# Attention maxima turned into rows on VectorE instead of TensorE, with another order of the first jobs

## The chip, the cores and the metric

One Trainium2 chip, all 8 cores, one program per core, no traffic between cores. The metric is the device time in microseconds of the slowest core. Cores 0 to 3 are one die, 4 to 7 the other.

## The reference, cut to what matters

A gated cross attention followed by a gated mixture of experts, on 32 batches of 56 tokens with 128 features; the context has 1500 rows of 96 features per batch.

```python
x = x + tanh(g_xattn) * attention(layernorm(x), ctx, ctx)      # 16 heads of 8, softmax over 1500 keys
x = x + tanh(g_ffn) * moe(layernorm(x))                        # 8 experts, top 2, hidden 512, exact gelu
# attention: softmax((q Wq + bq)(ctx Wk + bk)^T * 8**-0.5) (ctx Wv + bv), then Wo, bo
```

The softmax is made stable by a maximum per (head, query) over all keys. What bears on this case is how that maximum gets from where it is computed into the row of an operand of the score matmul.

## The kernel before, in words

Each core has 4 batches (b = 0 to 3) of 56 queries. Five engines run their own instruction streams and meet at semaphores. Keys are made in NG = 3 groups of 4 tiles of 125 keys (jobs `key`), values likewise (jobs `value`). A first pass over the scores gives only their maxima: 16 heads times 56 queries are 896 columns, in MT = 7 blocks of 128; for each block and each key group TensorE multiplies in one pass (`max_job`, L1055, matmul L1073, 84 in all) and VectorE reduces 500 columns to one maximum (L788). The blocks form two halves, 0 to 3 and 4 to 6 (n = 0, 1). When a half is complete, VectorE joins the three key groups and negates (`negate_max`, L792, L801).

The negated maxima then stand in column 0 of `neg_max` (128 partitions x 7 blocks x 128 columns, the rest zeros), one query per partition. The score matmul wants them as a row: row 96 (SR) of `q_quad`, against a row of ones in `keys`. The job `("row", b, n)` does it: TensorE multiplies each block by an identity (`row_job`, L1077, L1084, 4 blocks for n = 0, 3 for n = 1, 28 matmuls in all) into the PSUM bank `misc_ps`, and one copy brings row 0 of the result to `q_quad`: by VectorE for b = 0 (`place_row`, L804, L808), by ScalarE for b = 1 to 3 (L651, L657).

The second pass has 96 units u = (b, n, tile), with the tile innermost: two score matmuls (`score_unit`, L1112, L1130), one exponential of 448 columns on ScalarE (L731); six units later 48 small matmuls with the values (jobs `weigh`, L1145). Scores have 3 PSUM banks. A unit with b = 0, n = 0 waits at tiles 0, 4 and 8 for a third of the keys; unit 12, the first with b = 0, n = 1, waits for the whole second half of the keys.

The keys of the score matmul hold three 32-row pieces (high, low, high part) under each other. They are put there by SBUF to SBUF DMAs from the SP queue (`copy_key_rows`, L432, L435), each group after GpSimd has made its low part (`split_low`, L542, L550). For b = 0 these are 18 DMAs of 62.5 KB for the first half, in three thirds, then 6 of 187.5 KB for the second half; then come 12 of 187.5 KB for b = 1. The context of batch 2 is loaded from the ScalarE queue (L722) after the third value job.

The order is written out by hand. `FRONT` (L87) lists the jobs ahead of unit 0, `FRONT_BANKS` (L91) their PSUM banks, and `WORK` (L98) has, for each batch, 24 strings: the jobs that follow each unit (m a maximum, r a row, k a key, v a value, w a weigh, c the rounding of context, h an expert's hidden layer, g a piece of the gate, and single jobs of the output). TensorE, ScalarE and VectorE each walk through the same list and do their part. GpSimd has an order of its own (L563 on): `root` (the inverse root of the layer norm, L490), `value_ones` (L526), `spread_heads` (queries times a head mask, L493, L499), `split_low`, `spread_quads` (L505, L513). `spread_heads(1, 1)` stands at L594, behind the three `split_low` of batch 1 and two small instructions on the key weights; the fourth maximum of batch 1 waits for it.

At the start TensorE runs warm-up passes (`keep_warm`, L1238), transposes the first half of x (L1241), runs one more warm-up, projects the queries, makes key group 0, transposes the second half of x, makes key group 1, and goes into `FRONT`.

Of the kernel before, what the change touches and what calls it, by code (L numbers as in the profile page):

```python
# [48 lines left out]
def gated_xattn_moe(nc, x, ctxT_in, key_in, query_in, later_in, W1, W2, out):  # L49
# [20 lines left out]
    VW = 32  # L70
    VC = 2 * HD + 1
# [19 lines left out]
    FRONT_BANKS = {("key", 0, 0): "pv", ("key", 0, 1): "second", ("key", 0, 2): "pv", ("value", 0, 1): "pv",  # L91
                   ("key", 1, 0): "first", ("key", 1, 1): "pv"}
    WARM, WARM_COLS = 6, 208
# [5 lines left out]
        ("m", "mv", "mm", "mvm", "", "m", "mk", "mmm", "wr", "cm", "", "mmv", "m", "cm", "mckm", "m", "wmm",  # L99
         "k", "m", "mm", "wr", "mm", "m", "k"),  # L100
        ("", "mm", "mwm", "", "mvmm", "", "", "mv", "mc", "c", "mmwrm", "mm", "", "kmc", "", "m", "wm", "m",
         "km", "mm", "", "rmw", "", "k"),
        ("m", "mm", "vmw", "mv", "m", "mm", "r", "wa", "m", "", "d", "mm", "pm", "wm", "", "v", "mm", "", "v",
         "", "wy", "rm", "", "m"),
        ("tm", "ml", "", "w", "mm", "", "m", "mw", "g", "gg", "hr", "h", "g", "w", "g", "h", "", "h", "", "h",
         "", "s", "whb", "h")]
# [5 lines left out]
    with ExitStack() as stack:  # L112
# [62 lines left out]
        neg_max = sb("neg_max", [P, MT, P], F32R)  # L175
        ident_r = sb("ident_r", [P, P], F32R)
# [36 lines left out]
        query_w_loaded = sem("query_w_loaded")  # L213
        later_loaded = sem("later_loaded")
# [13 lines left out]
        ident_ready = sem("ident_ready")  # L228
# [98 lines left out]
        order = [("key", 0, 0), ("key", 0, 1)] + FRONT  # L327
# [12 lines left out]
        def read_of(job):  # L340
# [5 lines left out]
            if job[0] == "row":  # L346
                return rows_placed, 2 * job[1] + job[2] + 1
# [29 lines left out]
        for job in order:  # L377
            if job[0] not in ("max", "query", "select", "weigh", "hidden", "round", "apply", "gate"):
# [16 lines left out]
        def max_banks(b, i):  # L395

            return work_ps[:, max_slot[b, i]:max_slot[b, i] + max_size(b, i), 0:CK]

# [87 lines left out]
        def _(pool):  # L486
# [18 lines left out]
            def spread_quads(b):  # L505
# [6 lines left out]
                for g in range(QUADS):  # L512
                    last = nc.gpsimd.tensor_tensor(  # L513
# [4 lines left out]
                last.then_inc(q_quad_ready, 1)  # L518
# [51 lines left out]
            nc.gpsimd.memset(neg_max[:].bitcast(F32), 0.0).then_inc(neg_zeros_ready, 1)  # L570
# [23 lines left out]
            spread_heads(1, 1)  # L594
# [32 lines left out]
        def _(act):  # L627
            act.dma_start(key_w[:], key_in).then_inc(key_w_loaded, 16)
            act.dma_start(query_w[:], query_in).then_inc(query_w_loaded, 16)
# [21 lines left out]
            def row_job(b, n):  # L651

                first, end = ((0, MH), (MH, MT))[n]
# [55 lines left out]
            for t in range(TILES):  # L709
                act.wait_ge(q_copied[t], 1)  # L710
# [672 lines left out]
```

## Time and profile before

| | us |
|---|---|
| median of 3 runs (lowest to highest) | 134.16 (133.77 to 134.72) |
| the profiled execution, its own time | 134.24 |
| its span on the slowest core (core 3) | 132.4 |
| spans of the 8 cores | 131.5 to 132.4 |
| busy on core 3: TensorE, weight loads, VectorE, ScalarE, GpSimd | 126.3, 110.9, 85.0, 84.6, 54.0 |
| granted TensorE clock | 0.999 to 1.000 |

The span runs from the first to the last instruction of a core; the 1.84 us between span and time lie outside it. Matmuls are pipelined, so a busy TensorE is not TensorE at its peak. In the rows below PE is the matmul, PEld the weight load, DVE VectorE, ACT ScalarE, POOL GpSimd and SPq the DMA queue of SP. A timeline row is: start, length of the stretch, engine, line, operation, output<-inputs, count, and in brackets the idle time ahead of it with what ended it.

### The profile page before, as it was taken

Reading aid. Unit: us, or ns where it says so; the run is one execution under the profiler, and the core shown is the slowest. Engines: PE = TensorE matmul, PEld = TensorE weight load, DVE = VectorE, ACT = ScalarE, POOL = GpSimd, SP = SyncE. Lnnn points to the kernel's source line nnn. Section 1 sums busy time; section 2 is a strip of 40 time slices with the busy share of each in tenths; the row PEclk is TensorE's granted clock in tenths of the full one; section 3 lists DMA queues with packets and bytes.
Section 4 is the critical chain, followed back from the end, with each engine's and each line's share of the span. In section 5 each row is a group of like instructions: output and inputs, shape, how many; then the busy total and the mean of one; then the engine's idle time right before and its main releaser. Section 6 shows DMA issues by size and latency. Waiting matters only on the chain.

```text
span 132.4 us, 3822 instructions; the slowest of 8 cores (131.5 to 132.4 us)
## 1 busy us (share of the span) xinstructions
PE 126.3 (95%) x1508; PEld 110.9 (84%) x1508; DVE 85.0 (64%) x186; ACT 84.6 (64%) x178; POOL 54.0 (41%) x70
## 2 busy tenths in 40 slices
PE   6789999999999999999999999999999899999992
PEld 5547959778888898888888899889999799999992
DVE  5738967888785786857545864769532556666432
ACT  3339669767976689976848858975675780347300
POOL 7348686089898754986490010040000001400000
PEclk9999999999999999999999999999999999999999
DMA  3993459699998279979969988940000000000000
GB/s 85 175 241 74 98 109 255 140 199 234 210 221 188 90 150 199 234 165 242 267 169 207 225 192 194 264 181 5 0 0 5 0 0 5 0 2 17 5 0 17
DMA packets 5632, 16.77 MB, mean 127 GB/s; under 512 B 1327, under 2 KB 2956, under 8 KB 5614
## 3 DMA queue, kind: packets, MB, share of 16 engines
q1 hardware_dynamic: 5214, 15.68, 50.8%
q10 hardware_dynamic: 400, 0.85, 2.4%
q8 instruction: 12, 0.20, 0.6%
q14 instruction: 6, 0.05, 0.1%
HBM read 7.15 MB, written 0.11 MB: 55 GB/s over the span
## 4 chain that ended last, share of the span: by engine, by line
PE 89%; DMA 3%; POOL 3%; DVE 2%; ACT 1%; issue 1%; POOLq 0%
PE work_ps L1130 17%; PE work_ps L1073 15%; PE pv_ps L1145 14%; PE work_ps L1217 11%; PE work_ps L1233 11%; PE misc_ps L1095 7%; DMA x_nat<-x_dram 3%; PE misc_ps L1084 2%; PE pv_ps L1044 2%; PE work_ps L1044 1%; PE misc_ps L1050 1%; PE misc_ps L1053 1%; PE misc_ps L1051 1%; POOL key_l L550 1%; PE misc_ps L1157 1%; DVE xn L778 1%
## 5 line engine op out<-in xcount | busy, mean ns | idle before, releaser
L788 DVE TENSOR_REDUCE part_max<-work_ps 128x1 f32<-128x500 f32 (+1 forms) x78 | 52.4, 713 | 20.6 <-PE work_ps L1073 20.3
L731 ACT ACTIVATE prob_all<-work_ps 125x448 f32<-125x448 f32 x96 | 47.0, 545 | 12.9 <-PE work_ps L1130 12.3
L1130 PE MATMUL work_ps<-q_quad,keys 97*125 97x224 f32 x192 | 34.8, 284 | 0.1
L1130 PEld LDWEIGHTS work_ps<-q_quad,keys 97*125 97x125 f32 x192 | 29.8, 188 | 5.6 <-issue 2.5
L1073 PE MATMUL work_ps<-key_h,q_h 128*128 128x500 f32 x84 | 30.7, 410 | 0.6 <-POOL q_h L499 0.6
L1145 PE MATMUL pv_ps<-prob_all,val_gelu 125*17 125x112 f32 x768 | 21.5, 260 | 0.0
L1145 PEld LDWEIGHTS pv_ps<-prob_all,val_gelu 125*17 125x17 f32 x768 | 17.5, 97 | 2.5 <-ACT prob_all L731 1.1
L550 POOL TENSOR_TENSOR key_l<-key_full,key_h 128x500 fp32r<-128x500 f32 x12 | 15.0, 1256 | 6.6 <-ACT key_full L644 6.0
L1073 PEld LDWEIGHTS work_ps<-key_h,q_h 128*128 128x128 f32 x84 | 14.3, 191 | 2.9 <-issue 1.4
L1217 PE MATMUL work_ps<-x2T,w 128*128 128x112 f32 x128 | 16.4, 275 | 0.0
L1217 PEld LDWEIGHTS work_ps<-x2T,w 128*128 128x128 f32 x128 | 15.3, 192 | 0.2 <-issue 0.2
L490 POOL TENSOR_TENSOR rstd<-var_eps,minus_half 112x1 f32<-112x1 f32 x4 | 2.2, 550 | 31.2 <-DVE var_eps L773 31.2
L1095 PEld LDWEIGHTS misc_ps<-query_w,ctx_gelu 97*125 97x125 f32 x88 | 11.2, 187 | 0.5
L1095 PE MATMUL misc_ps<-query_w,ctx_gelu 97*125 97x128 f32 x88 | 11.6, 272 | 0.0
L925 DVE TENSOR_TENSOR ctx_gelu<-work_ps,later 128x448 f32<-128x448 f32 x8 | 5.0, 623 | 6.9 <-PE work_ps L1217 6.9
L917 DVE SCALAR_TENSOR_TENSOR x_out<-work_ps,gates_all,x_out 112x128 f32<-112x128 f32 x16 | 5.6, 349 | 5.9 <-PE work_ps L1233 5.8
L671 ACT ACTIVATE val_gelu<-misc_ps 125x512 f32<-125x512 f32 x11 | 6.6, 600 | 4.3 <-PE misc_ps L1095 4.0
L560 POOL TENSOR_TENSOR ctx_l<-ctx_gelu,ctx_h 97x500 fp32r<-97x500 f32 x6 | 7.5, 1259 | 3.7 <-ACT ctx_h L666 3.7
L513 POOL TENSOR_TENSOR q_quad<-q_mix,query_w 96x224 fp32r<-96x224 f32 x16 | 8.5, 559 | 1.1 <-ACT q_mix L716 1.1
L523 POOL TENSOR_TENSOR lexp<-euler,logit 112x8 f32<-112x8 f32 x2 | 3.3, 1650 | 12.2 <-DVE logit L867 12.2
L1233 PE MATMUL work_ps<-w,ctx_gelu 128*112 128x128 f32 x64 | 8.0, 274 | 0.1
L538 POOL TENSOR_TENSOR key_h<-key_full,zero 128x500 fp32r<-128x500 f32 x6 | 6.1, 1018 | 3.9 <-ACT key_full L644 3.9
(123 smaller groups left out, 146.4 us busy)
## 6 DMA issues: line engine op xcount, KB each, us to landing
keys<-key_h SPq DMA_DIRECT2D x28, 187.5 KB, 4.0
w<-W_dram SPq DMA_DIRECT2D x8, 512.0 KB, 8.3
keys<-key_l SPq DMA_DIRECT2D x14, 187.5 KB, 4.0
ctx_gelu<-ctxT_dram SPq DMA_DIRECT2D x2, 562.5 KB, 7.2
keys<-key_h SPq DMA_DIRECT2D x12, 62.5 KB, 2.4
ctx_gelu<-ctxT_dram SPq DMA_DIRECT2D x3, 187.5 KB, 5.6
ctx_gelu<-ctxT_dram ACTq DMA_DIRECT2D x1, 562.5 KB, 5.3
keys<-key_l SPq DMA_DIRECT2D x6, 62.5 KB, 2.5
```

Source lines behind the costliest of these rows:

```text
L513: last = nc.gpsimd.tensor_tensor(out=q_quad[b % 2][0:3 * QR, g].rearrange("p (h q) -> p h q", q=NQ), in0=q_mix[:, g:g + 1, tokens].to_broa ...
L550: nc.gpsimd.tensor_tensor(out=key_l[b % 2][:, tiles].rearrange("c t p -> c (t p)"), in0=key_full[:, i % NG], in1=key_h[b % 2][:, tiles].re ...
L560: nc.gpsimd.tensor_tensor(out=ctx_l[:, i % 2], in0=ctxT[b % 2][:, GT * g:GT * g + GT].rearrange("c t p -> c (t p)"), in1=ctx_h[:, i % 2].b ...
L671: nc.scalar.activation(val[b % 2][:, GT * g:GT * g + GT, :, 0:2 * HD], bank_of(("value", b, g))[0:KP].rearrange("k (t p d) -> k t p d", t= ...
L731: nc.scalar.activation(prob_of(u), scores_ps[0:KP, u % SB, 0:HALF], ACT.Exp, scale=SCALE).then_inc(exp_done, 1)
L788: nc.vector.reduce_max(part_max[:, m0:m1, g], max_banks(b, i), AX_X).then_inc(max_reduced, 1)
L1073: last = mm(banks[:, m - m0], q_h[b % 2][:].rearrange("p h q -> p (h q)")[:, m * P:(m + 1) * P], key_h[b % 2][:, GT * g:GT * g + GT], star ...
L1095: last = mm(bank[0:KP, t * D:(t + 1) * D], ctxT[b % 2][:, GT * g + t], wv_rows, start=True, stop=True)
L1130: last = mm(scores_ps[0:KP, u % SB, (g % 2) * QN:(g % 2 + 1) * QN], keys[0:KS, b % 2, g, t], q_quad[b % 2][0:KS, g], start=True, stop=True)
L1145: last = mm(pv_ps[VW * j:VW * j + VC, r * PQ:(r + 1) * PQ], val[b % 2][:, t, J * r + j, :], prob_of(u)[:, j * PQ:(j + 1) * PQ], start=(t = ...
L1217: last = mm(bank[:, sl * TP:(sl + 1) * TP], w1[:, e, sl * P:(sl + 1) * P], x2T[:, t * TP:(t + 1) * TP], start=True, stop=True)
L1233: last = mm(second_bank(k), gelu[t][:, e, sl * TP:(sl + 1) * TP], w2[:, e, sl * D:(sl + 1) * D], start=(sl == 0), stop=(sl == SL - 1))
```

## The change

Rows. `neg_max` becomes 128 x 7 x 32 wide. Behind each `negate_max` VectorE transposes the half in 32x32 blocks into `max_rows`, so that partition 32k of it holds the 32 maxima of the k-th quarter of each block. TensorE's row job, the identity copy `ident_r` (L702) and the use of the bank `misc_ps` for rows are gone. The copy to `q_quad` becomes four copies with SBUF source, one per quarter (128 elements each for n = 0, 96 for n = 1), on the same engines as before.

Front. Key group 0 is made in two halves, the first ahead of x's transpose, the second behind it in place of the warm-up pass there. Value group 0 comes ahead of key group 1, key group 1 and the query projection go behind maxima, the selection of the quads one maximum later. GpSimd computes the second `root` only after the first half of x is normalised, sets `value_ones` later, and does `spread_heads(1, 1)` ahead of the third `split_low` of batch 1. The load of the query weights is cut in two DMAs. `q_quad_ready` counts halves. `WORK` is rewritten; it holds the same jobs.

```diff
+    RB = 32
-    FRONT = [("max", 0, 0), ("query", 1), ("max", 0, 1), ("key", 0, 2), ("max", 0, 2), ("value", 0, 0),
-             ("max", 0, 3), ("select",), ("max", 0, 4), ("value", 0, 1), ("max", 0, 5), ("value", 0, 2),
+    FRONT = [("value", 0, 0), ("max", 0, 0), ("key", 0, 1), ("max", 0, 1), ("query", 1), ("max", 0, 2), ("key", 0, 2),
+             ("max", 0, 3), ("value", 0, 1), ("max", 0, 4), ("select",), ("max", 0, 5), ("value", 0, 2),
              ("key", 1, 0), ("row", 0, 0), ("key", 1, 1)]
-    WARM, WARM_COLS = 6, 208
+    WARM, WARM_COLS = 6, 192
     WORK = [
-        ("m", "mv", "mm", "mvm", "", "m", "mk", "mmm", "wr", "cm", "", "mmv", "m", "cm", "mckm", "m", "wmm",
-         "k", "m", "mm", "wr", "mm", "m", "k"),
+        ("mm", "vmm", "m", "", "vmm", "m", "kmm", "", "", "rw", "mmmcc", "v", "m", "m", "cmk", "mmwm", "",
+         "mm", "k", "m", "mrmw", "mm", "", "mk"),
...
-        neg_max = sb("neg_max", [P, MT, P], F32R)
-        ident_r = sb("ident_r", [P, P], F32R)
+        neg_max = sb("neg_max", [P, MT, RB])
+        max_rows = sb("max_rows", [P, MT, RB])
...
-            for t in range(TILES):
-                root(0, t)
+            root(0, 0)
+            pool.wait_ge(ln_done[0], 1)
+            root(0, 1)
             pool.wait_ge(query_w_loaded, 16)
-            value_ones(0)
-            value_ones(1)
...
             split_low(0, 2)
+            value_ones(0)
+            value_ones(1)
             spread_quads(0)
             spread_heads(1, 0)
-            for g in range(NG):
+            for g in range(2):
                 split_low(1, g)
+            spread_heads(1, 1)
+            split_low(1, 2)
...
-                nc.scalar.activation(q_quad[b % 2][SR:KS].rearrange("p g n -> p (g n)")[:, first * P:end * P],
-                                     misc_ps[0:KS - SR, 0:(end - first) * P], ACT.Copy).then_inc(rows_placed, 1)
+                for k in range(P // RB):
+                    last = nc.scalar.activation(row_place(b, n, k), row_block(n, k), ACT.Copy)
+                last.then_inc(rows_placed, 1)
...
                 nc.vector.tensor_reduce(neg_max[:, first:end, 0], part_max[:, first:end], AX_X, ALU.max, negate=True
                                         ).then_inc(neg_max_ready, 1)
+                dve.wait_ge(neg_max_ready, 2 * b + n + 1)
+                if b >= 1:
+                    dve.wait_ge(rows_placed, 2 * b + n - 1)
+                nc.vector.transpose(max_rows[:, first:end].rearrange("p m c -> p (m c)"),
+                                    neg_max[:, first:end].rearrange("p m c -> p (m c)")).then_inc(max_transposed, 1)
...
+            def first_key_half(n):
+
+                half = slice(n * GT // 2, (n + 1) * GT // 2)
+                if n == 0:
+                    claim(("key", 0, 0))
+                    pe.wait_ge(ctx_part[0], 16)
+                    pe.wait_ge(ctx_ones_loaded, 32)
+                last = mm(bank_of(("key", 0, 0))[:, n * CK // 2:(n + 1) * CK // 2], wk_rows, ctxT[0][:, half],
+                          start=True, stop=True)
+                if n == 1:
+                    last.then_inc(k_projected, 1)
...
-                    last = mm(bank[:, (m - first) * P:(m - first + 1) * P], neg_max[:, m], ident_r[:],
-                              start=True, stop=True)
...
             pe.wait_ge(key_w_loaded, 16)
+            first_key_half(0)
             transpose_x(0)
-            keep_warm()
+            first_key_half(1)
             project_queries(0)
-            key_job(0, 0)
             transpose_x(1)
-            key_job(0, 1)
```

## Rows read from the trace of the kernel before

**Rows 1.** The chain that ended last, grouped by line, slowest core.

```profile
by line: PE work_ps L1130 16.5%; PE work_ps L1073 15.0%; PE pv_ps L1145 14.5%; PE work_ps L1217 10.9%; PE work_ps L1233 10.8%; PE misc_ps L1095 7.4%; DMA x_nat<-x_dram 2.8%; PE misc_ps L1084 2.2%; PE pv_ps L1044 2.0%; PE work_ps L1044 1.3%;
```

**Rows 2.** Two stretches, core 3: length, busy per engine (count), granted clock, DMA share, GB/s.

```profile
20.00:36.00 16.00, 15.44 (x180) 13.24 (x178) 13.29 (x22) 12.85 (x29) 10.45 (x14) 1.00 0.92 205
53.00:72.00 19.00, 18.96 (x277) 16.43 (x279) 12.19 (x21) 14.83 (x31) 13.55 (x15) 1.00 0.89 215
```

**Rows 3.** Span and mean granted TensorE clock of three cores.

```profile
core 0: 131.5 us, clock 1.000
core 1: 132.2 us, clock 1.000
core 3: 132.4 us, clock 1.000
```

**Rows 4.** Weight loads: unit 12 on cores 0, 1 and 3, then unit 8 on core 1.

```profile
30.97 0.29 PEld L1130 LDWEIGHTS work_ps<-q_quad,keys 97*125 97x125 f32 x2 [0.35 <-DMA keys<-key_h]
...
31.67 0.30 PEld L1130 LDWEIGHTS work_ps<-q_quad,keys 97*125 97x125 f32 x2
...
31.69 0.29 PEld L1130 LDWEIGHTS work_ps<-q_quad,keys 97*125 97x125 f32 x2 [0.17 <-DMA keys<-key_h]
...
23.78 0.51 PEld L1130 LDWEIGHTS work_ps<-q_quad,keys 97*125 97x125 f32 x4 [1.21 <-DMA keys<-key_h]
```

**Rows 5.** Key-copy DMAs on SP: core 0 first, then core 3; last line gives landing.

```profile
10.74 0.58 SPq L435 DMA_DIRECT2D keys<-key_h  x1
...
11.69 0.58 SPq L435 DMA_DIRECT2D keys<-key_h  x1
...
27.35 1.97 SPq L435 DMA_DIRECT2D keys<-key_h  x2
...
keys<-key_h SPq DMA_DIRECT2D x1, 187.5 KB, 4.3
```

**Rows 6.** Timeline of the start, core 3.

```profile
5.34 1.09 POOL L490 TENSOR_TENSOR rstd<-var_eps,minus_half 112x1 f32<-112x1 f32 x2 [2.37 <-DVE var_eps L773]
5.93 1.03 DVE L778 TENSOR_SCALAR xn<-x_nat,mean_var,rstd 112x128 f32<-112x128 f32 x2
7.04 0.29 PE L1245 MATMUL misc_ps<-key_w,xn 112*128 112x112 f32 x1 [1.20 <-DVE xn L778]
8.61 1.37 POOL L499 TENSOR_TENSOR q_h<-q_full,query_w 128x448 fp32r<-128x448 f32 x1 [1.80 <-DVE q_full L973]
10.41 2.47 POOL L550 TENSOR_TENSOR key_l<-key_full,key_h 128x500 fp32r<-128x500 f32 x2 [0.43 <-ACT key_full L644]
```

**Rows 7.** Form of the later normalisations, VectorE, core 3; mean ns after busy us.

```profile
L778 DVE TENSOR_SCALAR xn<-x,mean_var,rstd 112x128 f32<-112x128 f32 x2 | 0.7, 342 | 0.4 <-POOL rstd L490 0.4
```

**Rows 8.** First maxima on VectorE and the first score, core 3.

```profile
10.50 7.21 DVE L788 TENSOR_REDUCE part_max<-work_ps 128x2 f32<-128x1000 f32 x6 [1.31 <-PE work_ps L1073]
19.56 0.45 PE L1130 MATMUL work_ps<-q_quad,keys 97*125 97x224 f32 x2
```

**Rows 9.** Waits behind GpSimd at 30.11, core 3.

```profile
30.11 0.30 PEld L1073 LDWEIGHTS work_ps<-key_h,q_h 128*128 128x128 f32 x2 [0.75 <-POOL q_h L499]
```

**Rows 10.** Row jobs on the chain: first, then first and last of six behind unit 12.

```profile
18.19 0.51 PE misc_ps L1084 x4
...
40.35 0.59 PE misc_ps L1084 x4
...
92.43 0.30 PE misc_ps L1084 x3
```

**Rows 11.** Forms: ScalarE and VectorE instructions nearest to the new ones.

```profile
L657 ACT ACTIVATE q_quad<-misc_ps 1x512 fp32r<-1x512 f32 x3 | 1.8, 586 | 1.4 <-PE misc_ps L1084 1.3
L808 DVE CAST q_quad<-misc_ps 1x512 fp32r<-1x512 f32 x1 | 0.7, 682 | 0.8 <-PE misc_ps L1084 0.8
L773 DVE TENSOR_SCALAR var_eps<-mean_var 112x1 f32<-112x1 f32 x4 | 0.6, 154 | 0.1
L702 ACT ACTIVATE ident_r<-key_w 128x128 fp32r<-128x128 f32 x1 | 0.3, 293 | 0.0
```

More of the change, by code:

```diff
@@ L325, in jobs_after @@
             return steps[units[u][0], u % STEPS]
-        order = [("key", 0, 0), ("key", 0, 1)] + FRONT
+        order = [("key", 0, 0)] + FRONT
         for u in range(len(units)):
@@ L345, in read_of @@
                 return val_copied, NG * job[1] + job[2] + 1
-            if job[0] == "row":
-                return rows_placed, 2 * job[1] + job[2] + 1
             return {"acc": (heads_ready, 1), "heads": (headsT_copied, 1), "project": (x1_ready, 1),
@@ L377, in gated_xattn_moe @@
         for job in order:
-            if job[0] not in ("max", "query", "select", "weigh", "hidden", "round", "apply", "gate"):
+            if job[0] not in ("max", "row", "query", "select", "weigh", "hidden", "round", "apply", "gate"):
                 bank = FRONT_BANKS.get(job, "misc")
@@ L512, in spread_quads @@
                 for g in range(QUADS):
-                    last = nc.gpsimd.tensor_tensor(
+                    half = nc.gpsimd.tensor_tensor(
                         out=q_quad[b % 2][0:3 * QR, g].rearrange("p (h q) -> p h q", q=NQ),
@@ L517, in spread_quads @@
                         op=ALU.mult)
-                last.then_inc(q_quad_ready, 1)
+                    if g % 2:
+                        half.then_inc(q_quad_ready, 1)
             def gate_exponentials(t):
@@ L701, in _ @@
             nc.scalar.activation(select[:, :, 4:5], ident_quads, ACT.Copy).then_inc(select_ready, 1)
-            nc.scalar.activation(ident_r[:], ident, ACT.Copy).then_inc(ident_ready, 1)
             copy_xnT(0)
             key_job(0, 0)
-            key_job(0, 1)
-            act.wait_ge(q_projected, 2)
-            nc.scalar.activation(q_full[:, TP:TOK], query_bank(1), ACT.Identity, bias=bq_c
-                                 ).then_inc(q_copied[1], 1)
-            for t in range(TILES):
-                act.wait_ge(q_copied[t], 1)
-            nc.scalar.activation(q_round[:], q_full[:], ACT.Copy).then_inc(q_rounded, 1)
-            for job in FRONT:
+            for job in FRONT:
+                if job == ("query", 1):
+                    act.wait_ge(q_projected, 2)
+                    nc.scalar.activation(q_full[:, TP:TOK], query_bank(1), ACT.Identity, bias=bq_c
+                                         ).then_inc(q_copied[1], 1)
+                    for t in range(TILES):
+                        act.wait_ge(q_copied[t], 1)
+                    nc.scalar.activation(q_round[:], q_full[:], ACT.Copy).then_inc(q_rounded, 1)
                 if job == ("select",):
@@ L802, in negate_max @@
                                         ).then_inc(neg_max_ready, 1)
+                dve.wait_ge(neg_max_ready, 2 * b + n + 1)
[3 more added lines that the diff above has]
+                                    neg_max[:, first:end].rearrange("p m c -> p (m c)")).then_inc(max_transposed, 1)
             def place_row(n):
-                first, end = ((0, MH), (MH, MT))[n]
                 dve.wait_ge(max_transposed, n + 1)
-                nc.vector.tensor_copy(q_quad[0][SR:KS].rearrange("p g n -> p (g n)")[:, first * P:end * P],
-                                      misc_ps[0:KS - SR, 0:(end - first) * P]).then_inc(rows_placed, 1)
+                for k in range(P // RB):
+                    last = nc.vector.tensor_copy(row_place(0, n, k), row_block(n, k))
+                last.then_inc(rows_placed, 1)
             def finish_acc():
@@ L1075, in max_job @@
                 last.then_inc(max_scored, 1)
-            def row_job(b, n):
-                bank = claim(("row", b, n))
-                pe.wait_ge(neg_max_ready, 2 * b + n + 1)
-                if b == n == 0:
-                    pe.wait_ge(ident_ready, 1)
-                first, end = ((0, MH), (MH, MT))[n]
-                for m in range(first, end):
-                    last = mm(bank[:, (m - first) * P:(m - first + 1) * P], neg_max[:, m], ident_r[:],
-                              start=True, stop=True)
-                last.then_inc(max_transposed, 1)
             def value_job(b, g):
@@ L1102, in select_quads @@
                 pe.wait_ge(q_split, 1)
-                pe.wait_ge(*read_of(("key", 0, 1)))
+                pe.wait_ge(*read_of(("key", 0, 2)))
                 for g in range(QUADS):
@@ L1118, in score_unit @@
                         pe.wait_ge(*keys_copied(b, n))
-                    if n == 0:
-                        pe.wait_ge(q_quad_ready, b + 1)
+                    pe.wait_ge(q_quad_ready, 2 * b + n + 1)
                     if u == 0:
@@ L1238, in keep_warm @@
             def keep_warm():
-                mm(pv_ps[:, 0:WARM_COLS], warm[:, 0:P], warm[:, 0:WARM_COLS], start=True, stop=True)
+                mm(max_ps[:, MB - 1, 0:WARM_COLS], warm[:, 0:P], warm[:, 0:WARM_COLS], start=True, stop=True)
             def transpose_x(t):
@@ L1271, in do @@
                     max_job(*job[1:])
-                elif job[0] == "row":
-                    row_job(*job[1:])
                 elif job[0] == "weigh":
```

36 lines of the change are left out of this document (19 added, 17 removed).

## The prediction

> **What bounds the kernel now.** I read the chain of waits by line first, then busy time by stretch, then the spans of the cores, then the waits on one unit in several cores. The chain is nearly all TensorE: scores, maxima, values and expert matmuls head it, and the row jobs (L1084) have 2.2% of it [rows 1]. 2.2% of 132.4 is 2.9 us. By stretch TensorE is busy 15.44 of 16.00 us and 18.96 of 19.00, while VectorE and ScalarE have 3 to 7 us of slack in each [rows 2]. So a matmul taken out behind 36 us is worth its own length.
>
> Ahead of that something else sets the time. Cores 0, 1 and 3 have spans of 131.5, 132.2 and 132.4 us [rows 3], and start unit 12 at 30.97, 31.67 and 31.69 us [rows 4]. The differences are 100.5, 100.5 and 100.7: a core ends 100.6 us after its unit 12, whenever that comes. On cores 0 and 3 unit 12 waits for a key copy, with 0.35 and 0.17 us of idle ahead of it; core 1 waited 1.21 us for one at unit 8 [rows 4]. The copies are issued one behind another on SP, on core 3 from 11.69 on; the last one that unit 12 needs is issued at 27.35 and lands 4.3 us later, at 31.65, against a start at 31.69 [rows 5]. The DMA engines are 0.92 busy in this time [rows 2]. I call unit 12 the wall: what TensorE gains ahead of it is kept only as far as the copies land earlier.
>
> **The front.** On core 3 GpSimd computes both roots in one go of 1.09 us from 5.34 on, and VectorE's two normalisations take 1.03 us beside it, so that x's transpose starts at 7.04 [rows 6]. With the second root and the ones held back, the first normalisation should cost what one costs with GpSimd at rest, 0.34 us [rows 7], and the transpose start at about 5.93 + 0.34 + 0.1 = 6.4, 0.65 us earlier. The first key half stands ahead of it and must not be late: TensorE sat idle for 1.20 us ahead of 7.04 [rows 6], and a key group is 0.88 us long (L1044 has 2.0% and 1.3% of the chain, 4.4 us for five groups [rows 1]), so half of one fits in. If its context landed only after 6.4, all would slip by up to 0.4, which the wall hides. The query weights' second DMA and the narrower warm-up I take as nothing: TensorE waits for x's transpose there. The other half takes the place of a warm-up pass, and key group 0 is complete some 0.8 us earlier relative to the transpose (one whole group and a warm-up pass stood there, now half a group does).
>
> GpSimd's part of the chain is: query spread 8.61 to 9.98, then idle 0.43 us for the key copy of ScalarE, then the first low part at 10.41 [rows 6]. Both terms shrink: 0.65 + 0.43 = 1.1 us on core 3, so SP's first copy would come at 10.6 instead of 11.69. VectorE's reductions, 7.21 us without a gap from 10.50, start 0.65 + 0.5 earlier since key group 1 no longer stands ahead of the first maximum; the first score, now at 19.56 [rows 8], comes at about 18. GpSimd's late `spread_heads(1, 1)`, for which TensorE waits 0.75 us at 30.11 [rows 9], comes ahead of a key that it doesn't need, and that wait goes too. Together TensorE could be at unit 12 by about 29.
>
> **What of it passes the wall.** Full credit is 1.1 us, none is 0. Core 0 issues its first copy 0.95 us ahead of core 3 (10.74 against 11.69) [rows 5] and starts unit 12 0.72 us ahead [rows 4]; core 1, whose unit 12 is not limited by the last copy, starts it only 0.02 ahead of core 3. The early copies are paced by issue, the late ones by busy DMA engines, and a copy moved ahead in the first part frees in the second less than its issue time. I take half, 0.5 us. The low parts of key groups 1 and 2 come later relative to the first, but SP needs 3.7 us for the six copies of a third (0.62 us each), so they are there in time.
>
> **The row jobs.** Eight go from TensorE. The first, 0.51 us, and the second lie ahead of the wall and are worth nothing by themselves. Six lie behind it: 2.9 - 0.51 = 2.4 us; the first and last of them read 0.59 and 0.30 [rows 10]. In the new `WORK` one maximum that was ahead of unit 12 is behind it. A maximum costs 15.0% of 132.4 over 84 matmuls, 0.24 us [rows 1]. Net behind the wall: 2.4 - 0.24 = 2.2 us. The bounds are 1.9 (0.30 for each job of three blocks and 0.45 for each of four, less 0.24 and rounding) and 3.3 (0.59 for each of the six, less 0.24).
>
> **What is added.** VectorE gets 8 transposes of 128 or 96 columns. No row shows one; the nearest are 154 ns for one column [rows 11] and 342 ns for 128 columns from SBUF [rows 7]. I take 0.25, so 2.0 us in all; with the two copies of batch 0 (682 ns for the first, [rows 11]) becoming eight at the same 0.15 to 0.34, about 1 us more. In 53 to 72 VectorE works 12.19 of 19.00 us [rows 2], and PSUM has three banks for maxima, so these 0.25 us are hidden. On the path they stand once, ahead of unit 0: negation, transpose and four copies are about 1.4 us where negation, matmuls and one copy were 1.85 (17.71 to 19.56, [rows 8]); a gain or loss there ends at the wall. The transpose is also a wait on its own engine for the negation, and behind it queue the reductions of the next batch: if that cover went, 8 x 0.1 us.
>
> ScalarE gets 24 copies with SBUF source for 6 with PSUM source. A copy of 128 columns from SBUF takes 293 ns, one row of 512 from PSUM 586 ns [rows 11]. Per job 4 x 0.293 - 0.586 = +0.59, and six times that 3.5 us. ScalarE works 14.83 of 19.00 us in 53 to 72 [rows 2]; in the new list each of the six row jobs stands in the step of a weigh or the step before it, and a weigh is 48 matmuls in which TensorE needs nothing new of ScalarE. So I take 0 for it; the ends are 0 and 3.5.
>
> The Trainium skill, VectorE: DVE Perf Modes, section on the TRN2 errata, says that instructions with SBUF source pay a fixed extra each time, so that many small ones are dearer than a large one: 350 cycles instead of 149 for a ScalarE copy of 128 elements. By the 149 cycles (at the page's 1.2 GHz, an estimate from that page) four copies would cost 0.50 us and the change would be free on ScalarE; by the 350 they double the job. The trace agrees with the dearer one, by its 293 ns.
>
> Nothing, or hidden: the missing `ident_r` copy and a smaller memset (both ahead of x's transpose on engines that wait), the bank freed of rows, halves counted in `q_quad_ready`. The rewritten `WORK` has the same jobs. It starts the gate nine units later; the cover is seven hidden layers and the tail, and without it the gate's steps would stand ahead of the first sum of experts, up to 1 us.
>
> **Sum.** The profiled execution took 134.24 with a span of 132.4; the median is 134.16, so the difference can be taken from the median. 134.16 - 0.5 (wall) - 2.2 (rows) = 131.5 us. Its own range is 130.6 to 132.5. A measurement of this kernel can tell about 1%, 1.3 us, from no change.
>
> **Rivals.** *The lead is kept.* If the copies move by all of 1.1 us, the time is 134.16 - 1.1 - 2.2 = 130.9; if the wall vanished, TensorE's lead of 31.7 - 29 = 2.7 us would count, 129.3. For it: issue paces the first 18 copies. Against it: the 0.92 DMA share [rows 2] and 4.3 us to land [rows 5].
>
> *The gain is partly filled again.* TensorE does less, so it comes sooner to scores whose banks wait for exponentials. If half of ScalarE's extra shows, 1.75 us, the time is 133.2. For it: ScalarE is at 78% in 53 to 72 and would be at 85. Against it: of 19.00 us TensorE idles 0.04, so it seldom waits for ScalarE now.
>
> *Slower: ScalarE takes over.* In batches 1 to 3, each row job's four copies stand in order ahead of the next exponential, and TensorE runs dry behind three banks. If all 3.5 us show, the time is 134.16 - 0.5 - 2.2 + 3.5 = 135.0. It decides from 2.7 of the 3.5 us. For it: the price of SBUF copies [rows 11]. Against it: the place beside weighs.
>
> *The clock falls at the wall.* TensorE would idle up to 2.7 us ahead of unit 12, in pieces at units 4, 8 and 12. The granted clock stays at 1.00 after idle stretches of 1.20 and 0.75 us [rows 2, 6, 9]; a longer one is not in this trace. At the lower level, 1.2 for 2.4 GHz, a us of work costs one more; from 2.7 us of such work the gain is gone. Taken at 2 us: 133.5.
>
> **Chances.** Forecast 0.62, lead kept 0.12, partly filled 0.15, ScalarE takes over 0.06, clock 0.05. Below 132.8 lie nearly all of the forecast's 0.62, the 0.12 and little else: faster 0.73. Slower by over 1% (above 135.5) needs ScalarE or the clock to cost more than worked out: 0.05. Between them 0.22. The range 130.1 to 133.3 takes in the forecast, the full credit of 1.1 and the half-filled case, and leaves out some 0.17.
>
> **What would show it.** Right: L1084 gone; unit 12 at about 31.2 on core 3 with 1.5 to 2.7 us of idle before it or before units 4 and 8, ended by DMA; a span that is unit 12 plus 98.4; SP's first copy at 10.6; x's transpose at 6.4; no wait for GpSimd at the fourth maximum of batch 1; ScalarE's copies at 0.29 and transposes near 0.25 us. Wrong: a span minus unit 12 still near 100.6 (rows gain filled), unit 12 at 30 or below (no wall), idle TensorE behind 36 us ended by exponentials, or a granted clock under 1 behind the wall.

## The result, and the profile after

The changed kernel takes **138.67 us** (median of 4, 138.27 to 139.76), the kernel before 133.97 beside it: a ratio of 1.036 [1.028, 1.044]. It is slower, where 131.5 us was forecast. The profiled execution took 138.27. Medians are over all executions of a kernel, while the ratios and their intervals leave out its slow ones (over 1.5% above its fastest), so that for a few experiments below the two differ.

The head of the page of the changed kernel (slowest core, core 0) and its chain by line:

```profile
span 136.3 us, 3797 instructions; the slowest of 8 cores (133.1 to 136.3 us)
...
PE   6899980799999999999999999999999989999992
...
PEclk9999999559999999999999999999999999999999
...
PE work_ps L1147 18%; PE work_ps L1102 16%; PE pv_ps L1162 15%; PE work_ps L1234 11%; PE work_ps L1250 10%; PE misc_ps L1113 7%; DVE q_quad L827 4%; DMA ctx_gelu<-ctxT_dram 3%; PE pv_ps L1079 1%; PE work_ps L1113 1%; PE misc_ps L1067 1%; PE
```

Against [rows 1], the row jobs (2.2%) are gone from the chain, and something that was never on it stands there with 4%: `DVE q_quad L827`, VectorE's placing of the rows of batch 0. TensorE's digits have a 0 in the seventh slice, and two slices at half clock right behind it. All cores have such a gap and such a fall of the clock; spans and clocks of some, against [rows 3]:

```profile
core 0: 136.3 us, clock 0.975
...
core 3: 135.2 us, clock 0.972
core 4: 133.5 us, clock 0.974
core 5: 135.9 us, clock 0.975
```

The timeline of core 0 at the first score, VectorE, GpSimd and TensorE alone (start, length, engine, line, operation, idle time before it and its releaser):

```profile
17.99 2.12 POOL L523 TENSOR_TENSOR q_quad<-q_mix,query_w 96x224 fp32r<-96x224 f32 x4 [0.80 <-ACT q_mix L730]
...
18.83 0.31 DVE L820 STREAM_TRANSPOSE max_rows<-neg_max 128x128 f32<-128x128 f32 x1
...
19.18 5.43 DVE L827 CAST q_quad<-max_rows 1x128 fp32r<-1x128 f32 x4
...
20.07 0.94 POOL L509 TENSOR_TENSOR q_h<-q_full,query_w 128x448 fp32r<-128x448 f32 x1
...
20.96 2.43 POOL L561 TENSOR_TENSOR key_l<-key_full,key_h 128x500 fp32r<-128x500 f32 x2
...
23.35 0.94 POOL L509 TENSOR_TENSOR q_h<-q_full,query_w 128x448 fp32r<-128x448 f32 x1
...
24.75 0.73 PE L1147 MATMUL work_ps<-q_quad,keys 97*125 97x224 f32 x2 [4.84 <-DVE q_quad L827]
```

Four copies of one row of 128 elements take 5.43 us, and TensorE waits 4.84 us for them. The chain of waits takes the four apart (start, length):

```profile
19.18 0.49 DVE q_quad L827
...
19.68 0.50 DVE q_quad L827
...
20.20 4.17 DVE q_quad L827
...
24.38 0.23 DVE q_quad L827
```

Two are dear, one takes 4.17 us, one takes 0.23. The long one ends at 24.37, where GpSimd's last operation ends (23.35 + 0.94 = 24.29). On every core the longest is 4.17 us. The same instruction at rest, in the groups by form with their mean ns, next to the two prices the forecast had taken from [rows 7, 11]:

```profile
L827 DVE CAST q_quad<-max_rows 1x96 fp32r<-1x96 f32 x4 | 1.0, 247 | 0.1
...
L672 ACT ACTIVATE q_quad<-max_rows 1x128 fp32r<-1x128 f32 x12 | 3.7, 307 | 0.2
...
L820 DVE STREAM_TRANSPOSE max_rows<-neg_max 128x128 f32<-128x128 f32 x4 | 1.2, 311 | 0.1
L820 DVE STREAM_TRANSPOSE max_rows<-neg_max 128x96 f32<-128x96 f32 x4 | 1.1, 278 | 0.1
```

So neither shape nor size makes the copy slow; a time at which it runs does. The second loss follows from the first. Stretches of core 0 (length, then busy us and count of PE, PEld, DVE, ACT, POOL, granted clock, DMA share, GB/s):

```profile
20.00:24.00 4.00, 0.00 (x0) 0.00 (x0) 3.99 (x2) 1.14 (x3) 4.00 (x5) 1.00 0.88 232
24.00:28.00 4.00, 3.25 (x13) 3.10 (x14) 1.86 (x4) 1.18 (x3) 0.29 (x1) 0.57 0.95 198
28.00:32.00 4.00, 4.00 (x21) 3.74 (x20) 1.94 (x3) 2.13 (x4) 0.00 (x0) 0.58 0.51 107
32.00:36.00 4.00, 4.00 (x58) 3.23 (x61) 3.46 (x7) 3.49 (x8) 0.69 (x1) 1.00 0.00 0
```

TensorE does nothing for 4 us at a granted clock of 1.00, and then works for 7 to 8 us at a mean of 0.57 and 0.58, that is mostly at 1.2 GHz; in 28 to 32 it is busy throughout and gets 21 matmuls through, in the next 4 us at 2.4 GHz 58 (of other shapes in part).

On each of the eight cores the clock is at half for 6.8 us, but it falls at different places. On core 0 that is at 24.5 us, just ahead of the first score; on core 2 it is at 19.9, 3.0 us ahead of its first score (22.87), with TensorE idle:

```profile
20.00:21.00 1.00, 0.00 (x0) 0.00 (x0) 1.00 (x1) 0.00 (x0) 1.00 (x2) 0.50 0.98 226
```

What falls into the idle time costs nothing, so the same fall of the clock is dearer on core 0 than on core 2.

Behind it the change does what it should. Unit 12 on cores 0 and 4, against [rows 4]:

```profile
38.36 0.30 PEld L1147 LDWEIGHTS work_ps<-q_quad,keys 97*125 97x125 f32 x2
...
35.56 0.30 PEld L1147 LDWEIGHTS work_ps<-q_quad,keys 97*125 97x125 f32 x2
```

136.3 - 38.36 and 133.5 - 35.56 are both 97.94 us; before it was 100.5. (Cores 3 and 6 have 99.1 and 99.4, with a longer last write; up to the issue of that write all eight cores have 96.0, and 98.6 to 98.8 before.) So behind unit 12 the kernel won 2.6 us, and it reached unit 12 later: at 38.36 on core 0, where it was 30.97.

### The profile page after: what moved, and what is told of

Read it like the earlier page. It is cut to its first block, busy times and chain, and to the rows that moved or that the text cites. A ratio compares the mean times of both kernels' runs of the same rounds, so it can differ in the third digit from the quotient of the medians.

```text
span 136.3 us, 3797 instructions; the slowest of 8 cores (133.1 to 136.3 us)
## 1 busy us (share of the span) xinstructions
PE 126.6 (93%) x1480; PEld 112.6 (83%) x1480; DVE 91.5 (67%) x200; ACT 88.3 (65%) x195; POOL 53.3 (39%) x70
## 4 chain that ended last, share of the span: by engine, by line
PE 88%; DVE 6%; DMA 3%; SPq 1%; issue 1%
PE work_ps L1147 18%; PE work_ps L1102 16%; PE pv_ps L1162 15%; PE work_ps L1234 11%; PE work_ps L1250 10%; PE misc_ps L1113 7%; DVE q_quad L827 4%; DMA ctx_gelu<-ctxT_dram 3%; PE pv_ps L1079 1%; PE work_ps L1113 1%; PE misc_ps L1067 1%; PE misc_ps L1070 1%; PE misc_ps L1068 1%; DVE part_max L802 1%; PE misc_ps L1174 1%; PE pv_ps L1113 1%
## 5 line engine op out<-in xcount | busy, mean ns | idle before, releaser
L1147 PEld LDWEIGHTS work_ps<-q_quad,keys 97*125 97x125 f32 x192 | 31.9, 194 | 11.1 <-issue 7.6
L1147 PE MATMUL work_ps<-q_quad,keys 97*125 97x224 f32 x192 | 36.0, 289 | 4.8 <-DVE q_quad L827 4.8
L1102 PE MATMUL work_ps<-key_h,q_h 128*128 128x500 f32 x84 | 32.6, 438 | 0.0
L1162 PE MATMUL pv_ps<-prob_all,val_gelu 125*17 125x112 f32 x768 | 21.5, 260 | 0.0
L1102 PEld LDWEIGHTS work_ps<-key_h,q_h 128*128 128x128 f32 x84 | 15.3, 203 | 2.1 <-issue 1.1
L500 POOL TENSOR_TENSOR rstd<-var_eps,minus_half 112x1 f32<-112x1 f32 x4 | 2.2, 550 | 24.5 <-DVE var_eps L787 24.0
L509 POOL TENSOR_TENSOR q_h<-q_full,query_w 128x448 fp32r<-128x448 f32 x7 | 6.9, 993 | 2.7 <-DVE q_full L992 2.7
L686 ACT ACTIVATE val_gelu<-misc_ps 125x512 f32<-125x512 f32 x10 | 6.0, 600 | 2.8 <-PE misc_ps L1113 2.7
```

What stands on the lines that cost most here:

```text
L509: nc.gpsimd.tensor_tensor(out=q_h[b % 2][:, heads8, :], in0=q_full[:, tokens].rearrange("p (a q) -> p a q", a=1).to_broadcast([P, HEADS // ...
L1102: last = mm(banks[:, m - m0], q_h[b % 2][:].rearrange("p h q -> p (h q)")[:, m * P:(m + 1) * P], key_h[b % 2][:, GT * g:GT * g + GT], star ...
L1147: last = mm(scores_ps[0:KP, u % SB, (g % 2) * QN:(g % 2 + 1) * QN], keys[0:KS, b % 2, g, t], q_quad[b % 2][0:KS, g], start=True, stop=True)
L1162: last = mm(pv_ps[VW * j:VW * j + VC, r * PQ:(r + 1) * PQ], val[b % 2][:, t, J * r + j, :], prob_of(u)[:, j * PQ:(j + 1) * PQ], start=(t = ...
```

## The experiments

P is the theory that a VectorE copy inside SBUF waits while GpSimd works; its rivals put the time of the copies elsewhere, and each text says what they expect. Times stand against 134.2 to 134.3 us for the kernel before on the same chip. "First score" and "unit 12" are read in each timeline as above.

**Rows placed by reductions.** The changed kernel; VectorE moves each piece by a maximum over an axis of length 1, which is the same data by another operation.

```
-  last = nc.vector.tensor_copy(row_place(0, n, k), row_block(n, k))
+  last = nc.vector.tensor_reduce(row_place(0, n, k), row_block(n, k).rearrange("p m (c a) -> p m c a", a=1), AX_X, ALU.max)
```

> The changed kernel, but VectorE places the two rows of batch 0 with a reduction over an axis of length 1 instead of a copy: same engine, same operands, same bytes. Theory P (port): VectorE's copy from SBUF to SBUF has to wait as long as GpSimd's instructions follow each other without a gap, and a reduction does not. Then the third placing takes 0.25 us instead of 4.17, the first score comes some 4 us earlier, TensorE does not idle long enough for its clock to fall, and the time is 129.5 to 132 us. Theory Q (place): something holds back any write into row 96 of q_quad, such as GpSimd's writes to the same tile or the key copies' DMA traffic. Then 4 us of stall stay and the time is 137 to 139.

Measured: 132.5 us, ratio 0.985 [0.978, 0.992]. On core 0, beside the same run of GpSimd work:

```profile
16.88 0.31 DVE L820 STREAM_TRANSPOSE max_rows<-neg_max 128x128 f32<-128x128 f32 x1
17.23 1.16 DVE L827 TENSOR_REDUCE q_quad<-max_rows 1x128 fp32r<-1x128 f32 x4
18.11 0.94 POOL L509 TENSOR_TENSOR q_h<-q_full,query_w 128x448 fp32r<-128x448 f32 x1
18.53 0.45 PE L1148 MATMUL work_ps<-q_quad,keys 97*125 97x224 f32 x2 [0.57 <-DVE q_quad L827]
19.01 2.47 POOL L561 TENSOR_TENSOR key_l<-key_full,key_h 128x500 fp32r<-128x500 f32 x2
```

1.16 us in place of 5.43, TensorE's wait 0.57 in place of 4.84, the clock at 0.994 to 1.000 on all cores. One operation in eight instructions was all of the loss against the kernel before. The first score comes at 18.2 to 19.1 us, unit 12 at 30.6 to 31.2. P had put the time at 129.5 to 132; why it stays above is asked further below.

**Rows placed by ScalarE.** The changed kernel; batch 0's rows go to ScalarE, as those of the others.

```
-  elif job[0] == "row" and job[1] >= 1:
+  elif job[0] == "row":
...
-  elif job[0] == "row" and job[1] == 0:
-      place_row(job[2])
```

> The changed kernel, but ScalarE places the two rows of batch 0 too, as it does for batches 1 to 3. P: four copies of 0.3 us, behind the key copies on ScalarE; the first score comes some 3 us earlier than in the changed kernel, no fall of the clock, 130 to 132.5 us, up to 0.7 behind the reduction variant. Q: as slow as the changed kernel, 137 to 139.

Measured: 134.04 us, 0.997 [0.994, 1.001]. The copies take 1.26 us for four, but start only when ScalarE gets to them; TensorE's wait before the first score is 1.69 us on every core (0.57 with reductions). On cores 3 and 4 the clock falls behind it, at 19.9 and 21.5 us, for 3.4 us. On cores 6 and 7 it had fallen at 8.5 and 8.0 us, behind waits of 2.23 and 1.80 us of the first key half for its context. So the stall of 4 us is gone here too, with another engine, but the time misses the 130 to 132.5 that P expected.

**GpSimd waits.** The changed kernel; GpSimd waits for the rows behind its first quads, so that the copies have nothing beside them.

```
   spread_quads(0)
+  pool.wait_ge(rows_placed, 1)
   spread_heads(1, 0)
```

> The changed kernel, VectorE's copies unchanged, but GpSimd waits after its four spread_quads instructions until the first row is placed. P: the copies wait for the spread_quads at most, 0.3 to 0.5 us each, then run at 0.25; GpSimd loses under 0.7 us, which nothing waits for; 130 to 132.5 us. If the copies are slow for another reason than GpSimd (Q, or a slow access of VectorE to partition 64 or 96), the third still takes about 4 us and the time is 138 or more.

Measured: 133.22 us, 0.988 [0.981, 0.995], 0.7 above P's range; TensorE's wait before the first score is 0.89 us. The copies are the changed kernel's own, the operands too: with GpSimd's run cut, they are short. The four take 1.48 us, on core 0 too. That speaks for P against any theory on the copies themselves.

**The run made long in the old order.** The kernel before with only the new rows (below, "the new rows alone"), and one spread of heads moved ahead. In the new rows alone, GpSimd pauses 0.64 us for ScalarE, and the copies get through:

```profile
16.92 0.94 POOL L506 TENSOR_TENSOR q_h<-q_full,query_w 128x448 fp32r<-128x448 f32 x1
...
17.36 1.29 DVE L819 CAST q_quad<-max_rows 1x128 fp32r<-1x128 f32 x4
18.50 2.47 POOL L557 TENSOR_TENSOR key_l<-key_full,key_h 128x500 fp32r<-128x500 f32 x2 [0.64 <-ACT key_full L651]
```

```
   spread_heads(1, 0)
+  spread_heads(1, 1)
   for g in range(NG):
       split_low(1, g)
...
-  spread_heads(1, 1)
   ctx_low(2, 0)
```

> The kernel before with the new rows (VectorE's four copies for batch 0), its own front and its own order of the jobs, and with one GpSimd operation, the second spread of batch 1's heads (0.94 us), moved ahead of the low parts, so that GpSimd no longer pauses 0.64 us for ScalarE's key copy in the middle of its work. If a VectorE copy inside SBUF waits until GpSimd's unbroken run ends: the four copies take 3 to 4.5 us in place of 1.29, the first score comes at 21 to 22.5 in place of 18.6 to 19.2, the time is 138 to 140 (it was 136.3 without the move). If the copies merely last longer beside any busy GpSimd: they stay at 1.3 to 1.8 us, the first score at 19 to 19.6 and the time within 0.5 us of 136.3.

Measured: 140.25 us, 1.045 [1.039, 1.050], clock 0.974 to 0.988 on every core, first score at 21.7 to 22.1. GpSimd's rows on core 4, and the four copies in its chain of waits:

```profile
16.77 1.83 POOL L506 TENSOR_TENSOR q_h<-q_full,query_w 128x448 fp32r<-128x448 f32 x2
...
18.57 2.43 POOL L557 TENSOR_TENSOR key_l<-key_full,key_h 128x500 fp32r<-128x500 f32 x2
```

```profile
17.20 0.59 DVE q_quad L819
17.80 3.27 DVE q_quad L819
21.09 0.22 DVE q_quad L819
21.32 0.23 DVE q_quad L819
```

The stall was made at will, by moving an operation of *another* engine that shares no data with the copies. The long copy ends at 21.07, GpSimd's run at 18.57 + 2.43 = 21.00. This was P's sharpest expectation, with its size; the time is 0.25 us above its range.

**Stall kept, TensorE kept busy.** The changed kernel, with 13 warm-up passes in TensorE's wait, to price the clock alone.

```
+  pe.wait_ge(max_reduced, FIRST_PAIRS)
+  for i in range(13):
+      keep_warm()
```

> The changed kernel with its stall, but TensorE fills the wait ahead of the first score with 13 more warm-up passes of 192 columns (about 4.4 us) into a free bank. It tells the price of the clock from that of the stall. If the fall of the granted clock to half for one stretch of some 3.4 us costs TensorE half of it, the clock stays at 1.0 and the time is 136.3 to 137.3 (138.3 less 1.7, with up to 0.5 for passes that overrun). If the wall at unit 12 hides it, the time stays at 138 to 139.

Measured: 136.96 us, 1.011 [1.001, 1.020], clock 1.000 on all cores. The medians differ by 1.7 us from the changed kernel's 138.67, but this kernel's four times lie between 135.10 and 137.54, too far apart for a price. The traces give it core by core. From the first score to unit 12 this kernel takes 10.5 us on every core, the changed one 12.3 to 13.6. So the fall of the clock costs 1.8 to 3.1 us, 2.4 in the mean: least on core 2, where it fell 3.0 us before the work came back, most on core 0. With reductions the same stretch takes 11.8 to 12.4 us, 1.7 more than here in the mean, mostly since TensorE then waits for key copies (0.5 to 1.7 us). That much of a stall the wall takes in.

**The new rows alone.** The kernel before with the new rows (VectorE's transposes, the copies, no row jobs on TensorE), the front and `WORK` as they were.

```
-  row_job(*job[1:])
...
+  nc.vector.transpose(max_rows[:, first:end].rearrange("p m c -> p (m c)"), neg_max[:, first:end].rearrange("p m c -> p (m c)")).then_inc(max_transposed, 1)
```

> The kernel before with the new rows alone (transposes, four copies, VectorE's from SBUF for batch 0), front and WORK as before. P: in the old order GpSimd stands still for 0.6 us soon after the maxima of the first half are complete (19.43, waiting for ScalarE's key copy), so the copies get in there or wait for the whole run of four low parts behind it; the first score at 19.3 to 20 if they get in, 23 or later if not. Time 131.3 to 132.3 if they get in (2.4 us of matmuls behind the wall gone), 135 to 138 if not.

Measured: 136.31 us, 1.009 [1.003, 1.015], clock 1.000. There is no stall (first score 18.6 to 19.2), and yet nothing is won, where 131.3 to 132.3 was expected: a clear miss. Span minus unit 12 is 101.0 to 101.2, not 98 (102.8 on core 6, with a long last write). On core 6, and by the same 2.5 us on all cores, TensorE waits for ScalarE's rows behind unit 12 (engine, line waited for, us in total, times, longest):

```profile
PE work_ps L1130 <- ACT q_quad L664: 2.5, 3, 1.2
```

That is about what the row jobs had cost; in the changed kernel no such wait stands behind unit 12.

**The same with ScalarE for all rows.** The kernel of the last experiment, and in it:

```
-  elif job[0] == "row" and job[1] >= 1:
+  elif job[0] == "row":
```

> The kernel before with the new rows alone, all of them placed by ScalarE. P: no wait on GpSimd anywhere; first score near 20.5 since four copies of 0.3 stand between ScalarE's key copies; unit 12 at the wall (31.0 to 31.9); 131.3 to 132.5 us. If the 4 us stall belonged to the transposes or to max_rows, it would be seen here too and the time be 135 or more.

Measured: 137.18 us, 1.022 [1.019, 1.025]: expected 131.3 to 132.5, a clear miss. What I had not seen stands in the view of waits again, core 6:

```profile
PE work_ps L1128 <- ACT q_quad L664: 4.2, 4, 1.7
```

TensorE waits for ScalarE's row copies: 1.7 us ahead of the first score, and behind unit 12 the same 2.5 us as in the last experiment. In the old `WORK` a row job stands near the scores that need it; that of batch 3 follows unit 10 of its batch, for unit 12, and in the new `WORK` it follows unit 8. Matmuls with one copy of 0.59 us behind them fit into the shorter lead; four copies of about 0.3 us do not.

**The new front alone.** The changed kernel with the old rows (row jobs on TensorE, one copy from PSUM), so the new front, GpSimd's new order and the new `WORK`.

```
-  nc.vector.transpose(max_rows[:, first:end].rearrange("p m c -> p (m c)"), neg_max[:, first:end].rearrange("p m c -> p (m c)")).then_inc(max_transposed, 1)
...
+  last = mm(bank[:, (m - first) * P:(m - first + 1) * P], neg_max[:, m], ident_r[:], start=True, stop=True)
...
+  elif job[0] == "row":
+      row_job(*job[1:])
```

> The changed kernel's front, GpSimd order and WORK, with the old row jobs on TensorE (identity matmuls, one copy from PSUM, by VectorE for batch 0). P: VectorE's copy has a PSUM source and doesn't wait for GpSimd (682 and 550 ns as before), so the first score comes at 18 to 19.5, unit 12 stays at the wall, and the rows' 2.2 to 2.7 us behind it are not won: 133 to 134.5 us, the same as before. If the new front were itself the loss, it would be 136 or more.

Measured: 138.03 us, 1.030 [1.024, 1.036]; expected 133 to 134.5, again a miss, and in the range (136 or more) that was to mean that the new front is itself the loss. The trace puts most of it elsewhere. Unit 12 comes at 30.6 to 33.7 us, 0.6 later than before in the mean, while span minus unit 12 is 102.6 to 102.7 on all cores, 2.1 more than before. Of these, 1.1 us is one wait of the last row job for the negated maxima (with 0.2 ahead of unit 12 in the line below), and 0.4 another for ScalarE's copy; neither stands behind unit 12 in the kernel before:

```profile
PE misc_ps L1103 <- DVE neg_max L810: 1.3, 2, 1.1
```

The stretches of core 4 from 53 us give TensorE's busy time; front alone, then rows alone, then the changed kernel with reductions:

```profile
53.00:72.00 19.00, 19.00 (x286) 16.40 (x281) 11.65 (x22) 13.84 (x30) 12.18 (x14) 1.00 0.78 195
72.00:90.00 18.00, 17.57 (x242) 15.62 (x241) 11.42 (x24) 13.96 (x30) 0.55 (x1) 1.00 0.90 224
90.00:105.50 15.50, 14.40 (x236) 13.56 (x236) 7.95 (x27) 8.59 (x18) 1.65 (x1) 1.00 0.02 4
```

```profile
53.00:72.00 19.00, 18.19 (x276) 15.53 (x275) 12.34 (x23) 16.14 (x39) 13.48 (x15) 1.00 0.84 211
72.00:90.00 18.00, 16.78 (x253) 14.72 (x257) 11.78 (x29) 14.79 (x33) 2.20 (x2) 1.00 0.75 207
90.00:105.50 15.50, 15.05 (x259) 14.01 (x255) 8.21 (x26) 10.23 (x22) 0.00 (x0) 1.00 0.01 2
```

```profile
53.00:72.00 19.00, 19.00 (x286) 16.63 (x285) 13.12 (x27) 16.81 (x39) 11.04 (x13) 1.00 0.84 201
72.00:90.00 18.00, 18.00 (x290) 16.26 (x289) 11.98 (x28) 15.12 (x36) 1.40 (x2) 1.00 0.81 205
90.00:105.50 15.50, 14.98 (x240) 13.95 (x240) 8.39 (x28) 10.93 (x19) 0.80 (x1) 1.00 0.01 2
```

Busy TensorE over the three: 50.97, 50.02 and 51.98 of 52.50 us. With the kernel before, four cases are there for span minus unit 12:

| | old order | new order |
|---|---|---|
| old rows | 100.5 | 102.6 |
| new rows | 101.1 | 97.9 |

"New order" is all that is not rows: front, GpSimd's order and `WORK`, which no run takes apart. Either half alone loses 0.6 or 2.1 us; together they win 2.6. The gain belongs to the pair.

**Key group 0 whole again.** The kernel with reductions; group 0 of the keys in one piece behind the queries.

```
-  first_key_half(0)
   transpose_x(0)
-  first_key_half(1)
+  keep_warm()
   project_queries(0)
+  key_job(0, 0)
```

> The variant with reductions (132.5 us), but key group 0 is whole again, behind the query projection, with a warm-up pass behind x's transpose as before. In the variant with reductions the first key half waits for its context on up to 6 of 8 cores (0.2 to 1.5 us) and x's transpose stands behind it, at 6.1 to 6.9. Theory H (the half delays): the transpose starts at 5.9 to 6.1 on all cores, the first score 0.1 to 0.6 later than that would give, and the time is the same or better by up to 0.5 us: 131.7 to 132.5. Rival (the half gains its 0.4 us and more): 132.8 to 133.3.

Measured: 133.15 us, 0.993 [0.989, 0.997]. That lies in the rival's range, but the first run with reductions (132.5) was a low one: the same kernel once more gives 133.12 (below). The intervals of this run and of the next two overlap: the halves are worth less than can be told.

**First half behind the transpose.** The kernel with reductions; nothing of the context is waited for ahead of x's transpose.

```
-  first_key_half(0)
   transpose_x(0)
-  first_key_half(1)
+  first_key_half(0)
   project_queries(0)
+  first_key_half(1)
```

> The changed kernel with VectorE's placement by reductions, and with the first key half moved behind x's first transpose (transpose, first key half, queries, second key half), so that no transfer of the context is waited for ahead of the transpose. If the wait for the context ahead of x's transpose (up to 1 us on some cores) is what is still lost in the front: transpose at 5.9 to 6.3 us on all cores, key copies of SyncE up to 0.5 us earlier on the late cores, unit 12 at 30.4 to 31.0, time 131.5 to 132.5, a little below the run with reductions alone. If the transfers of keys set unit 12 however early they are issued (0.3 to 1.2 us of waits stood there before): no difference from the run with reductions alone, 132.3 to 133.3.

Measured: 133.01 us, 0.990 [0.986, 0.994]. The transpose comes at 5.95 to 6.18 us on every core, and no time is won: the first score is no earlier (18.4 to 20.5 us, against 18.2 to 20.8 in the run below), nor is unit 12 in the mean (30.8 and 30.9), with waits for key copies of up to 1.6 us on a core. This is what was expected if the wall takes it. On core 6 such a wait of 1.62 us stands ahead of unit 12 (31.08), and the clock falls behind it, at 32.8: 1.5 us more than on the other cores from unit 12 to the last write.

**Reductions once more.** The kernel with reductions, unedited, beside the last two.

> The changed kernel with VectorE's placement by reductions, once more, in more rounds, beside the kernel before on the same chip. The first run gave a ratio of 0.985 [0.978, 0.992]. If that is the gain of the change without its stall, the ratio lies within 0.982 to 0.992 again (132 to 133.2).

Measured: 133.12 us (12 executions), 0.992 [0.989, 0.996]. The first run had 0.985 [0.978, 0.992]: the version beats the kernel before, by about 1 us rather than the 1.7 of its first run.

**Why not 131.5.** The mean over the eight cores' spans is 129.3 us in the first run and 129.6 in the second, against 131.8 for the kernel before: 2.2 to 2.5 us less, near the 2.7 that was forecast. But the time is the slowest core's, and the cores differ more: in the second run the slowest is 1.5 us above the mean (131.1), before 0.8 (132.6). Part of it is that the cores come less evenly to unit 12: at 29.4 to 32.3 us in the second run, where it was 31.0 to 31.7 before. The latest is core 2: its first key half waited 1.44 us for its context, x's transpose came at 7.39, and the clock was at half from 8.7 to 12.1. Part of it is the last write. SP's last issue (start, length) on core 0, with reductions and then in the kernel before:

```profile
126.72 0.33 SPq L492 DMA_DIRECT2D out_dram<-x_out  x1
```

```profile
129.54 0.33 SPq L482 DMA_DIRECT2D out_dram<-x_out  x1
```

130.1 - 126.72 is 3.4 us, 131.5 - 129.54 is 2.0. In the profile of before all eight cores have 1.9 to 2.0; in the three profiles of the first run, the second and the half moved behind the transpose, ten of 24 cores have 3.3 to 3.8. What makes a last write long was not tried and stays open.

## Why the prediction was wrong

The step that failed is in "What is added": VectorE's eight copies for batch 0 were priced "at the same 0.15 to 0.34, about 1 us more", and the path ahead of unit 0 at "about 1.4 us where negation, matmuls and one copy were 1.85 ...; a gain or loss there ends at the wall". The four on the path took 5.43 us, and the loss was larger than any slack at the wall. The price came from instructions at rest, the operation runs beside GpSimd, and the old copy had read PSUM, the new one reads SBUF. A sign of it stood in the rows that the forecast used: two normalisations of `xn`, SBUF to SBUF, took 1.03 us beside GpSimd's roots [rows 6] and 0.34 each at rest [rows 7]. It was read for the front and not carried over to the copies.

Point by point:

- *x's transpose at 6.4, SP's first copy at 10.6 on core 3*: 6.40 and 10.55. On cores 0 and 5 the transpose came at 7.0, since the key half ahead of it waited for its context; core 0:

```profile
6.03 1.17 PE L1079 MATMUL pv_ps<-ctx_gelu,key_w 97*128 97x250 f32 x2 [0.51 <-DMA ctx_gelu<-ctxT_dram]
...
7.00 0.39 PE L1262 MATMUL misc_ps<-key_w,xn 112*128 112x112 f32 x1
```

  A slip "by up to 0.4" was foreseen, "which the wall hides"; it is 0.9 against core 0 of before, where the transpose started at 6.09, as the half takes 1.17 us here and not the 0.44 of half a group. Nor does the wall always hide it: in the second run with reductions the two cores with the latest transposes (7.39 and 7.11) have the latest unit 12 (32.27 and 32.06).
- *First score at about 18*: 22.7 to 24.8 with the copies, 18.2 to 19.1 with reductions. The difference is the failed step.
- *Unit 12 moves by 0.5 us*: with the stall gone, 30.6 to 31.2 (mean 30.9) against 30.97 to 31.69 [rows 4] (mean of eight cores 31.4), with waits for key copies of 0.5 to 1.7 us on a core. Right, though the 0.5 was a guess, half of a range from 0 to 1.1. The two experiments on the first key group, which moved TensorE's start and not the time, support the wall.
- *The row jobs, 2.2 us behind unit 12*: 2.6 (100.5 to 97.94). Right in the changed kernel. But the forecast took the gain as a property of the rows; the table above shows that it needs the new order too: in the old one 2.5 us of waits for the rows take its place.
- *ScalarE's copies 0.293 us each, hidden*: 0.307 and 0.280, hidden in the new `WORK`. In the old one they are near the rival "ScalarE takes over": 2.5 us of waits behind unit 12.
- *Transposes 0.25*: 0.311 and 0.278, hidden.
- *No wait for GpSimd at the fourth maximum of batch 1*: right, the 0.75 us of [rows 9] are gone.
- *The clock*: named as a rival at the wall; it fell at a wait of 4.84 us for VectorE ahead of unit 0, and cost 1.8 to 3.1 us. At the wall itself it fell on one core of eight with the half behind the transpose, and there cost 1.5.

In sum: 138.67 minus 132.5 to 133.1 with reductions is 5.6 to 6.2 us. The copies' excess (5.43 - 1.16 = 4.3) and the clock (2.4) are 6.7, of which the wall takes in 1.7: 5.0. What is left, 0.6 to 1.2, goes with the slowest core, which is 2.0 us above the mean in the changed kernel and 1.0 to 1.5 with reductions. The rest down to 131.5, 1.0 to 1.6 us, goes with the spread of the cores too: their mean fell by nearly what was forecast.

The Trainium skill names a mechanism that fits: SBUF — State Buffer, section "Who interferes with whom", says that VectorE's copies and casts, in a mode that uses two ports, and GpSimd exclude each other, the second to start being blocked until the first is through, and that on trn2 a `tensor_reduce` never contends. The runs agree in both halves: 4.17 us blocked as a copy, 1.16 us for four as reductions; that the copies ran in such a mode is read from this agreement alone. They go further in one respect: the long copy was not let in when the GpSimd instruction then running ended, but only behind four in a row (three in the old order with the long run).

## What to carry to other kernels

Price an operation by where it will run: before a copy between SBUF tiles goes to VectorE, look at what GpSimd does then, and whether it has a gap. A reduction over an axis of length 1 did the copy without the wait. When work is taken from the engine that sets the time, its replacement needs a lead in the order of the jobs; try rows and order apart and together, and read span minus a fixed point of the program to see which part of the kernel won.

## What was not expected of the hardware

- VectorE's blocked copy got in at two boundaries between GpSimd's spreads of 0.53 us (19.67 and 20.18), and then at none of three more (21.0, 22.2, 23.4); in the old order with the long run it got in at one (17.8) and missed two (18.6, 19.8). Why some boundaries let it in was not settled.
- Behind the same wait of 4.84 us TensorE's clock fell at different places: from 3.0 us ahead of the first score (core 2) to 0.2 ahead (core 0), and stayed at half for 6.8 us on each core. A wait of 1.69 us on all eight cores (rows by ScalarE) brought it down on two of them, for 3.4 us; one of 1.81 us (reductions once more, core 4) did not.
- A last write of the same size takes 1.9 to 2.1 or 3.0 to 3.8 us, on some cores of some executions.
